# Norm weights folded beside the first norms, and the first two groups' norms passed through VectorE

**Profiler page.** How to read it: one execution, slowest core, us unless ns; L and a number is a source line. 1 busy time by engine, 2 the same in 40 slices (tenths; PEclk the granted TensorE clock), 3 DMA queues, 4 the chain that set the end, 5 groups by cost and what they waited for, 6 DMA issues and landing times. The chain is left out here.

```text
span 1923.2 us, 47934 instructions
## 1 busy us (share of the span) xinstructions
PE 1660.6 (86%) x16440; PEld 1240.5 (64%) x16440; DVE 1377.6 (72%) x4167; ACT 1182.7 (61%) x5362; POOL 1142.0 (59%) x1187
## 2 busy tenths in 40 slices
PE   3599999999997899599999999997998499789970
PEld 2256666666666566256666767675766389789970
DVE  1389998999887577378888888875675367466662
ACT  0288788887886343278787877773544166456640
POOL 3588888888754366465656565533226547770376
PEclk9799999999999899599999999998998699899995
DMA  3000000016000000000000000002201123342342
GB/s 88 17 7 13 8 7 13 7 56 166 2 2 2 1 1 1 7 4 5 5 4 5 4 6 4 2 2 85 54 23 50 43 76 118 104 126 75 91 135 74
DMA packets 115263, 71.76 MB, mean 37 GB/s; under 512 B 18064, under 2 KB 109200, under 8 KB 115024
## 3 DMA queue, kind: packets, MB, share of 16 engines
q1 hardware_dynamic: 94208, 45.35, 8.5%
q0 software_dynamic: 8672, 17.59, 3.1%
q10 hardware_dynamic: 12144, 5.77, 1.1%
HBM read 36.16 MB, written 32.51 MB: 36 GB/s over the span
## 5 line engine op out<-in xcount | busy, mean ns | idle before, releaser
L557 ACT ACTIVATE a_e<-a_ps_s,a_nmax 128x128 f32<-128x128 f32 (+1 forms) x2048 | 675.5, 373 | 200.5 <-DVE a_nmax L663 200.3
L843 POOL TENSOR_TENSOR a_e<-a_e,a_rden 128x512 f32<-128x512 f32 (+1 forms) x512 | 443.1, 869 | 332.2 <-DVE a_rden L680 328.9
L557 ACT ACTIVATION_READ_ACCUMULATOR a_e<-a_ps_s,a_nmax 128x1 f32 x2048 | 477.2, 233 | 0.0
L430 PE MATMUL a_ps_t<-ident,a_e 128*128 128x128 f32 (+1 forms) x2048 | 327.6, 285 | 46.3 <-POOL a_e L843 46.2
L430 PEld LDWEIGHTS a_ps_t<-ident,a_e 128*128 128x128 f32 (+1 forms) x2048 | 234.4, 146 | 197.8 <-POOL a_e L843 115.8
L663 DVE TENSOR_REDUCE a_nmax<-a_ps_s 128x4 f32<-128x512 f32 (+1 forms) x512 | 283.8, 576 | 22.0 <-PE a_ps_s L416 21.4
L1488 ACT ACTIVATE f_he<-f_bank,f_w 128x128 f32<-128x128 f32 x608 | 173.9, 369 | 97.7 <-PE f_bank L1392 97.7
L672 DVE TENSOR_TENSOR a_eT<-a_ps_t,later 128x512 f32<-128x512 f32 x256 | 175.8, 687 | 50.1 <-PE a_ps_t L430 46.3
L676 DVE COPY a_eT<-a_ps_t 77x512 f32<-77x512 f32 x256 | 174.4, 681 | 52.1 <-PE a_ps_t L430 47.8
L1855 POOL DMA_INDIRECT f_h<-y_slots,f_slot_no x128 | 127.0, 992 | 113.2 <-DMA y_slots<-f_y 75.7
L1392 PE MATMUL f_bank<-f_xT,f_w 128*128 128x128 f32 x1216 | 166.3, 281 | 12.7 <-issue 10.2
(11 more groups left out here) (217 smaller groups left out, 2791.2 us busy)
## 6 DMA issues: line engine op xcount, KB each, us to landing
f_x<-x_slots SPq DMA_DIRECT2D x152, 64.0 KB
y_slots<-f_y SPq DMA_DIRECT2D x152, 64.0 KB
x_slots<-zeros SPq DMA_DIRECT2D x1, 4608.0 KB, 29.1
a_xin<-in_x SPq DMA_DIRECT2D x16, 256.0 KB, 2.8
f_xin<-in_x SPq DMA_DIRECT2D x16, 256.0 KB, 2.9
out<-xr ACTq DMA_DIRECT2D x16, 256.0 KB
x_slots<-zeros SPq DMA_DIRECT2D x1, 3072.0 KB, 13.7
x_slots<-zeros SPq DMA_DIRECT2D x1, 2048.0 KB, 27.4
```

The lines of the kernel that those rows point to most:

```text
L430: last = nc.tensor.transpose(ps_t[j % 2][0:keys, bcols(b)], e[:, j, b, :], w.ident[:, :])
L557: last = nc.scalar.activation(e[:, j, b, :], ps_s[j][:, b * WIDE:b * WIDE + keys], ACT.Exp, bias=nmax[:, j, b:b + 1], accum_out=den[:, n % ...
L843: nc.gpsimd.tensor_tensor(e[:, j, :, :], e[:, j, :, :], by, ALU.mult).then_inc(e_scaled, 1)
```

**Starting point.**

| what | before |
|---|---|
| median of 3 runs | 1929.43 us (1924.47 to 1936.29) |
| the profiled execution's own time | 1924.95 us |
| its span | 1923.2 us, 47934 instructions |
| TensorE matmul busy | 1660.6 us (86%) |
| TensorE weight load busy | 1240.5 us (64%) |
| VectorE busy | 1377.6 us (72%) |
| ScalarE busy | 1182.7 us (61%) |
| GpSimd busy | 1142.0 us (59%) |
| mean granted TensorE clock | 0.936 |

**Task.**

```python
x = x + tanh(g_xattn) * xattn(layernorm(x), ctx)     # x: 64 x 128 x 128, ctx: 64 x 77 x 64
x = x + tanh(g_ffn) * moe(layernorm(x))              # 8 experts, top 2, d_ff 512

def mha(x, y, ..., causal):                          # a1: y = x, causal; a2: y = ctx
    xn, yn = ln(x, lnx_g, lnx_b), ln(y, lny_g, lny_b)
    q, k, v = xn @ wq, yn @ wk, yn @ wv              # 16 heads of 32
    a = softmax(q @ k.T * 32 ** -0.5)                # then masked where causal
    x_out = x + (a @ v) @ li1_w + li1_b
    return x_out + gelu(ln(x_out, ln3_g, ln3_b) @ li2_w + li2_b) @ li3_w + li3_b
```

**Change tried.**

`prepare` is gone. The first attention's block loads its own input first and its weights in the order of their use, all on one queue; its bias products and folds are instructions of that block, in three parts (q and k, v, hidden layer). Weights that are needed only later are loaded behind the third group's input, and those of the second attention are folded in the MLP's block. GpSimd's constants are filled at the head of the first attention. In both attentions the first two groups are normed by VectorE, with only the roots from GpSimd, and the second group's statistics come ahead of the value copies. The affine part of ln1 is written straight into the residual buffer, so its own buffer x1 goes; GpSimd's norms and residuals of later groups stand in other chunks than before. The core of the diff:

```diff
-def prepare(nc, d, w):
...
+def fold_norms(nc, aw, v, cols, bias_v, part, done):
+    scale = float(HEAD_D) ** -0.5
+    if part == "qk":
+        nc.vector.tensor_scalar(aw.bq[:, :], cols[:, 0:HC], scale, None, ALU.mult)
+        nc.vector.tensor_copy(aw.bk[:, :], cols[:, HC:2 * HC])
+        nc.vector.tensor_scalar(aw.wq[:, :], aw.wq[:, :], v["xg"][:, :], scale, ALU.mult, ALU.mult)
+        nc.vector.tensor_scalar(aw.wk[:, :], aw.wk[:, :], v["yg"][:, :], None, ALU.mult).then_inc(done, 1)
+    elif part == "v":
+        nc.vector.tensor_copy(aw.bv[:, :], bias_v[:, :])
+        nc.vector.tensor_scalar(aw.wv[:, :], aw.wv[:, :], v["yg"][:, :], None, ALU.mult).then_inc(done, 1)
+    elif part == "up":
+        nc.vector.tensor_tensor(aw.b2[:, :], cols[:, 2 * HC:2 * HC + FC], v["li2b"][:, :], ALU.add)
+        nc.vector.tensor_scalar(aw.li2[:, :], aw.li2[:, :], v["g3"][:, :], None, ALU.mult).then_inc(done, 1)
+def bias_products(nc, aw, v, cols, bias_v, part, done):
+    if part == "qk":
+        for c in range(HC):
+            hd = slice(c * P, (c + 1) * P)
+            nc.tensor.matmul(cols[:, c:c + 1], aw.wq[:, hd], v["xb"][:, :], start=True, stop=True)
+            last = nc.tensor.matmul(cols[:, HC + c:HC + c + 1], aw.wk[:, hd], v["yb"][:, :],
+                                    start=True, stop=True)
+    elif part == "v":
+        cy = v["yb"].shape[0]
+        last = nc.tensor.matmul(bias_v[:, :], v["yb"][:, :].to_broadcast([cy, P]), aw.wv[:, :],
+                                start=True, stop=True)
+    elif part == "up":
+        for f in range(FC):
+            last = nc.tensor.matmul(cols[:, 2 * HC + f:2 * HC + f + 1], aw.li2[:, f * P:(f + 1) * P],
+                                    v["b3"][:, :], start=True, stop=True)
+    last.then_inc(done, 1)
+def norm_vectors(stack, nc, a, cy):
+    def sb(name, shape):
+        return stack.enter_context(nc.sbuf_tensor(name, shape, F32))
+    return dict(xg=sb(a + "_xg", [C, 1]), xb=sb(a + "_xb", [C, 1]), yg=sb(a + "_yg", [cy, 1]),
+                yb=sb(a + "_yb", [cy, 1]), g3=sb(a + "_g3", [C, 1]), b3=sb(a + "_b3", [C, 1]),
+                li2b=sb(a + "_li2b", [P, FC]))
...
-        x1 = sb("x1", [P, BG, C]) if self_attn else None
...
+            fold_cols, fold_v = ps_s[0], ps_s[1]
...
+                body(0, 0)
+                load(aw.wq, "a1_wq", qk_loaded)
+                load(aw.wk, "a1_wk", qk_loaded)
+                for dst, n in (("xb", "lnx_b"), ("yb", "lny_b"), ("xg", "lnx_g"), ("yg", "lny_g")):
+                    load_column(vecs[dst], "a1_" + n, qk_loaded)
+                load(aw.wv, "a1_wv", v_loaded)
+                body(1, 1)
+                load(aw.li2, "a1_li2_w", up_loaded)
+                load(vecs["li2b"], "a1_li2_b", up_loaded)
+                load_column(vecs["b3"], "a1_ln3_b", up_loaded)
+                load_column(vecs["g3"], "a1_ln3_g", up_loaded)
+                load_row(aw.li1b, "a1_li1_b", out_loaded)
+                load_row(aw.li3b, "a1_li3_b", out_loaded)
+                load_square(aw.li1, "a1_li1_w", out_loaded)
+                body(2, 0)
...
+                load_square(aw.li3, "a1_li3_w", w.behind_loaded)
...
+                for g in range(3, G):
+                    body(g, g % 2)
...
+                if self_attn and g == 0 and (what, c) == ("q", 0):
+                    pe.wait_ge(qk_folded, 1)
+                if self_attn and g == 0 and (what, c) == ("v", 0):
+                    pe.wait_ge(v_folded, 1)
...
+            if self_attn:
+                pe.wait_ge(qk_loaded, 16 * 6)
+                bias_products(nc, aw, vecs, fold_cols, fold_v, "qk", qk_biases)
+                pe.wait_ge(v_loaded, 16)
+                bias_products(nc, aw, vecs, fold_cols, fold_v, "v", v_biases)
+                pe.wait_ge(filled, 12)
+                piece(0, 0)
+                pe.wait_ge(up_loaded, 16 * 4)
+                pe.wait_ge(qk_folded, 1)
+                bias_products(nc, aw, vecs, fold_cols, fold_v, "up", up_biases)
+            for i in range(1 if self_attn else 0, FIRST):
                 piece(0, i)
...
+                act.wait_ge(gates_loaded, 16 * 2)
+                nc.scalar.activation(w.tanh[:, :], gates[:, :], ACT.Tanh).then_inc(tanh_done, 1)
...
+            def normed(dst, src, m, r, batches_of):
+                rows = dst.shape[0]
+                for b in range(BG):
+                    last = nc.vector.tensor_scalar(dst[:, b, :], batches_of(src, b), m[0:rows, b, 0:1],
+                                                   r[0:rows, b:b + 1], ALU.subtract, ALU.mult)
+                return last
+            def from_buffer(src, b):
+                return src[:, b, :]
+            def first_apply(g):
+                dve.wait_ge(rstd_done, g + 1)
+                if self_attn:
+                    dve.wait_ge(x1_mult, g)
+                    normed(xhat, xin[g % 2], mv, rstd, from_buffer).then_inc(xhat_done, 1)
+                else:
+                    if g > 0:
+                        dve.wait_ge(proj, (g - 1) * NP + Z + 1)
+                    normed(z, w.xr, mv, rstd, lambda src, b: src[:, batch_cols(g, b)]).then_inc(z_done, 1)
+            def affine(g):
+                x1 = w.xr[:, cols(g)].rearrange("p (b c) -> p b c", c=C)
+                if g == 0:
+                    dve.wait_ge(rows_loaded, 16 * 2)
+                dve.wait_ge(xhat_done, g + 1)
+                nc.vector.tensor_tensor(x1, xhat[:, :, :], over_batches(w.rows["ln1_g"][:, :], C),
+                                        ALU.mult).then_inc(x1_mult, 1)
+                dve.wait_ge(x1_mult, g + 1)
+                nc.vector.tensor_tensor(x1, x1, over_batches(w.rows["ln1_b"][:, :], C), ALU.add).then_inc(x1_done, 1)
+            def second_apply(g):
+                dve.wait_ge(rstd2_done, g + 1)
+                if g > 0:
+                    dve.wait_ge(proj, (g - 1) * NP + Y + 1)
+                if self_attn:
+                    normed(z, w.xr, mv2, rstd2, lambda src, b: src[:, batch_cols(g, b)]).then_inc(z_done, 1)
+                else:
+                    normed(yn, yin[g % 2], mv2, rstd2, from_buffer).then_inc(y_done, 1)
...
+            def fold(part, biases, done):
+                dve.wait_ge(biases, 1)
+                fold_norms(nc, aw, vecs, fold_cols, fold_v, part, done)
             first_norm(0)
-            second_norm(0)
+            if self_attn:
+                first_apply(0)
+                affine(0)
+                second_norm(0)
+                fold("qk", qk_biases, qk_folded)
+                second_apply(0)
+                fold("v", v_biases, v_folded)
+                first_norm(1)
+                fold("up", up_biases, up_folded)
+            else:
+                second_norm(0)
+                first_apply(0)
+                second_apply(0)
+                first_norm(1)
+                second_norm(1)
             for i in range(FIRST):
                 take_v(0, i, 0)
+            first_apply(1)
+            if self_attn:
+                affine(1)
+                second_norm(1)
+                first_norm(2)
+            else:
+                second_apply(1)
             for j in range(HPC):
                 maxima(0, j)
+            if self_attn:
+                second_apply(1)
             for i in range(FIRST, NP):
                 take_v(0, i, 0)
-            first_norm(1)
-            second_norm(1)
-            first_norm(2)
-            if LEAD > 2:
-                first_norm(3)
             for n in range(CHUNKS):
                 chunk(n)
...
+            def norms(n):
+                g, c = divmod(n, HC)
+                late = 1 if g == 0 else 0
+                if c == late and g + LEAD < G:
+                    first(g + LEAD)
+                if c == 1 + late and self_attn and g + LEAD < G:
+                    affine(g + LEAD)
+                if c == 2 + (late if self_attn else 0) and g + 2 < G:
+                    second(g + 2)
+                if self_attn and c == 3 and g > 0:
+                    residuals(g)
+                if not self_attn and c == 1:
+                    residuals(g)
             def chunk(n):
-                g, c = divmod(n, HC)
                 if n > 0:
                     scale(n - 1, 3)
-                if c == 0 and g + LEAD < G:
-                    first(g + LEAD, (g + LEAD) % 2)
-                if c == 1 and g + 2 < G:
-                    residuals(g + 2)
-                if c == 2 and g + 2 < G:
-                    second(g + 2, g % 2)
-                if c == 3 and g + 3 < G and self_attn:
-                    affine(g + 3)
-                for j in range(3):
-                    scale(n, j)
+                    norms(n)
+                scale(n, 0)
+                if self_attn and n == 0:
+                    affine(2)
+                scale(n, 1)
+                scale(n, 2)
...
-            for g in range(2):
-                first(g, g)
-                if self_attn:
-                    affine(g)
```

(144 more changed lines are left out.)

29 lines of the change are left out of this document (15 added, 14 removed).

**Effect.** The kernel now needs 2.8% less time.

| | before | after |
|---|---|---|
| median, first pair | 1930.17 us (4 runs) | 1876.01 us (1874.21 to 1879.33, 4 runs) |
| ratio | | 0.9721, 95% interval 0.9688 to 0.9754 |
| median, second pair | 1925.71 us (11 runs) | 1876.29 us (1874.04 to 1878.11, 6 runs) |
| ratio | | 0.9733, 0.9707 to 0.9760 |
| the profiled execution's own time | 1924.95 us | 1874.21 us |

The account below looks back on a forecast made before the run. Where the change acts, it took latency chains starting both attentions, not throughput, as the bound. Terms -33 - 19 + 3 - 11 = -60 us led from 1929.4 to 1869 us, range 1852 to 1890.

Parts of the forecast that it names:

- The start: First attention, input load to first transposes of z: the 16 us chain starts near 1 instead of 32, gaining 33 us.
- I keep about 21: First attention, first transposes of z to GpSimd's first scaling of e: about 21 of 40 us remain, 19 us less.
- Between the attentions: Before the MLP's transposes at 635.29: the second block's products, 7.4 us, move where TensorE idled 4.66; 3 us charged, folds included.
- The second attention: Its head: the 4.67 us before 812.34 and most of the 7.7 us to the first scaling go, 11 us less.
- Steady chunks hold the same work, so I count nothing there: Steady chunks, named after the second attention's term: their work stays the same, so nothing was added to the sum.
- The rival: First attention: GpSimd's shifted norms and residuals delay scalings some 5 us in each of 16 groups, 80 us, 1949; slower 0.03.

**Why the prediction was right, and where one of its steps missed.**

The range of 1852 to 1890 us held both medians, 1876.0 and 1876.3, and the direction was right. The main cause of the outcome is the one it named: the first attention's chain starts at once instead of after a 33 us stage of loads and folds. With only that stage put back the kernel took 1902.0 us, which gives up 25.7 of the 49.4 us gained. The forecast gain of 60 us was 6 to 11 too large. Point by point:

- The start. The forecast let the chain from the input load to the first transposes of z, 16 us long, begin near 1 and end at about 15, 33 us earlier. By its own numbers it is 1 + 16 = 17 and 31 us; measured were 16.59, and 31.6 us less (48.18 before). That the chain was still 16 us long is luck, as two effects that the forecast did not price cancelled: VectorE's norm made it 3.4 us shorter, and running beside the loads and the folds made it 3.9 us longer. With the stage put back, the chain took 11.9 us after its load instead of 15.8. In the changed kernel the first input took 5.1 us to land instead of 2.9, and the second norm waited for the bias products and their fold.
- From those transposes to the first scaling of e (the exponentials of the scores), "I keep about 21" of 40 us, so 19 less. It kept 20.7, so the interval is right, but it is the wrong one to count. TensorE's first turn (transposition) of e came 25.8 us after its transposes (24.9 in a second profile), 41.4 before: 15.6 less. The scaling itself moved by 51.2 us, but TensorE still had group 1's transposes and projections ahead of the turn (38.29 to 42.40), which before it had done while waiting for GpSimd. With group 1's norms put back behind the value copies the kernel took 1886.8 us, with the norms back on GpSimd 1883.8 us: the position is worth about 10.5 us, the engine about 7.5, both attentions together.
- Between the attentions, 3 us more for the second attention's products and folds, moved into the MLP: it was 3.3 in one profile of the changed kernel (the lead fell from 47.6 to 44.3) and 1.6 in the other. In the first, the products ran from 583.90 to 589.56, and the MLP's first transposes, whose input was ready at 587.63, waited for them.
- The second attention, 11 us less: this is the step that failed. At the first turn of e the stage had gained 8.5 us, at the first value product, two chunks of heads later, only 2.6. The forecast counted to the first scaling and put nothing behind it.
- "Steady chunks hold the same work, so I count nothing there": right in the first attention's long middle (521.82 and 521.08 us), wrong for chunk 1 of the second. Work that leaves a prologue lands in a chunk; here the root and the norm of group 2, which had stood ahead of the first scaling, were put to two residuals between two later scalings, 5.6 us of GpSimd. The stretch from the first turn of e to the first value product grew from 13.95 to 19.85 us. TensorE waited there for 1.45 us and then, behind these pieces, for 2.18 us, and the granted clock, which had just risen from 0.50 (1.2 GHz) to 1.00 (2.4 GHz), was back at 0.50 after the first of these waits. In another profile of the same kernel it fell only with the wait behind these pieces, 4.07 us, and the stretch was as long, 19.7 us. With the residuals moved into the prologue that wait was 1.63 us, the clock stayed up and the stretch was 15.8 us, though the kernel's time, 1876.2 us, did not move measurably. So the crowding is shown in the stretch, and its price in the kernel's time is not.
- Not in the sum as a term of its own: GpSimd also has fewer pieces of groups 1 to 3 ahead of the first attention's first scaling. With the stage, the position and the engine all put back, so that little else of the change was left, the first scaling came 8.0 us earlier than before and the kernel took 1920.2 us, 6 us less than the kernel before beside it (ratio 0.9963, 0.9933 to 0.9993).
- The rival, GpSimd's moved work costing 5 us in each of 16 groups, did not come: the long middle of the first attention took 521.8 us before and 521.1 after. A price was paid once, at the head of the second attention.

Summed from the trace: 31.6 (start) + 15.6 (to the first turn of e) - 0.3 (to the first value product) + 0.7 (the long middle) - 3.3 (between the attentions) + 2.6 (second attention) = 46.9 us to the second attention's first value product. The 4 us of the rest lie in the stretch behind it, 491.3 us before and 487.0 after, in which no norm was moved; in the variants it took 485.5 to 498.1, and the runs leave open what made the difference.

The Trainium skill says in "TensorE: Matmul & The Clock Gate", section "What's actually happening", that the throttled state is the default and activity releases it. The trace agrees: at the head of the second attention the granted clock rose from 0.50 to a mean of 0.82 in the 3 us to 773, while TensorE worked without a break, and was 0.50 in the 6 us from 776, after TensorE had waited 1.45 us for a scaling.

**What to carry to other kernels.**

Loads and one-time folding need no stage of their own: start the first input's chain at once and let the folds run beside it, which was worth half of this gain. Price the chain as it then runs, beside the other loads and folds: here that took back 3.9 us. Measure the gain of an earlier start at the engine that sets the pace (TensorE's first turn of e), not at the engine that feeds it. When work is taken out of a prologue, look up the chunk that receives it: pieces that stand together between two scalings hold up TensorE, and where the clock is low in the same stretch it grows by more than they hold (5.9 us here, for 3.1 us of root and norm).

**What the runs showed of the hardware.**

VectorE's norm was slowed by GpSimd working beside it. With the residuals moved into the second attention's prologue, the four 77x64 instructions of the context's norm took 2.94 us beside GpSimd's additions at 738.54 to 741.02, and 0.98 us in the changed kernel, alone; the slowest single one took 1296 ns against a median of 304. In the changed kernel the same shows in the first attention, where group 1's z took 1.90 us at 30.13 beside GpSimd's norm at 30.14, and group 0's took 1.11 at 15.33:

```profile
15.33 1.11 DVE L665 TENSOR_SCALAR a_z<-xr,a_mv,a_rstd 128x128 f32<-128x128 f32 x4
...
30.13 1.90 DVE L665 TENSOR_SCALAR a_z<-xr,a_mv,a_rstd 128x128 f32<-128x128 f32 x4
30.14 1.04 POOL L870 TENSOR_TENSOR a_xhat<-a_xhat,a_rstd 128x512 f32<-128x512 f32 x1
```

The Trainium skill's "GPSIMD Engine Reference", section "8. Key points", says that GpSimd shares its SBUF interfaces with VectorE and contends with VectorE instructions in a 2-port mode or with two inputs in SBUF. The trace agrees in that these instructions slowed, to three times for one group of four; in which mode they ran, no run here shows. In the kernel before, a VectorE instruction of 0.14 us (median; 128x4 numbers) took 0.92 us from 74.93 to 75.85, beside a GpSimd subtraction from 74.78 to 75.82: it ended when GpSimd's did. Whether passing a norm to VectorE pays depends on what GpSimd does meanwhile. The 1.90 us at 30.13 are still less than the 2.2 us of GpSimd's own subtraction and multiplication (28.95 to 31.18), but the 2.94 us are more than the 1.4 us in which GpSimd did the same norm of the context in the kernel before (783.36 to 784.73). And filling GpSimd's idle time in a prologue isn't free for VectorE.
